# Writing the attention mix back into PSUM before its split, and chaining GpSimd's split pieces

### Which function is being tuned?

```python
# for each of the two layers
qh = (LN(x) @ wq + bq).reshape(b, q_len, 16, 128)
kh = concat((kv @ wk + bk).reshape(...), bias_k)      # one extra key
vh = concat((kv @ wv + bv).reshape(...), bias_v)      # one extra value
weights = softmax(einsum('bqhk,bthk->bhqt', qh, kh) / sqrt(128))
ctx = einsum('bhqt,bthk->bqhk', weights, vh).reshape(b, q_len, 16 * 128)
x = x + ctx @ wo + bo
```

### What does the change do?

The tile `mix_full` is gone. `mix_second` writes the full value over the second half of `x_ps` in PSUM, and `mix_lo` reads it there, so its operands are one PSUM tile and one SBUF tile, where before both were in SBUF. TensorE may overwrite `x_ps` for the next pair only when `mix_lo` has read it (`x_lo` in place of `mix_ready`), and `mix_second` no longer waits for the `mix_lo` of the pair before. Separately, GpSimd counts a semaphore up at the end of each of the first three pieces of a split and waits for it before it issues the next piece.

```diff
-        spread, mix_sum, v_add, mix_full = (c_raw[:, i * 2 * QN:(i + 1) * 2 * QN].rearrange("p (a q) -> p a q", a=2) for i in range(4))
+        spread, mix_sum, v_add = (c_raw[:, i * 2 * QN:(i + 1) * 2 * QN].rearrange("p (a q) -> p a q", a=2) for i in range(3))

             def split_lo(n, half):
                 pool.wait_ge(w_hi[half], n)
                 s = n % SLOTS[half]
                 for piece in range(LO_PIECES):
                     at = slice(piece * HALF // LO_PIECES, (piece + 1) * HALF // LO_PIECES)
                     ins = nc.gpsimd.tensor_tensor(wS[half][:, s, LO, at], raw[half][:, n % RAW_SLOTS, at], wS[half][:, s, HI, at].bitcast(F32),
                                                   ALU.subtract)
+                    if piece + 1 < LO_PIECES:
+                        link(ins)
                 ins.then_inc(w_lo[half], 1)

             def mix_second(n):
-                if n > 1:
-                    dve.wait_ge(x_lo, n - 1)
                 dve.wait_ge(first_term_ready, n)
-                nc.vector.tensor_tensor(mix_full, x_ps[:, :, 1], mix_sum, ALU.add).then_inc(mix_ready, 1)
+                nc.vector.tensor_tensor(x_ps[:, :, 1], x_ps[:, :, 1], mix_sum, ALU.add).then_inc(mix_ready, 1)

             def mix_lo(n):
                 dve.wait_ge(mix_ready, n)
                 dve.wait_ge(x_hi, n)
-                nc.vector.tensor_tensor(mixS[:, LO], mix_full, mixS[:, HI].bitcast(F32), ALU.subtract).then_inc(x_lo, 1)
+                nc.vector.tensor_tensor(mixS[:, LO], x_ps[:, :, 1], mixS[:, HI].bitcast(F32), ALU.subtract).then_inc(x_lo, 1)

             def head_outputs(n):
                 pe.wait_ge(w_lo[1], n)
                 if n > 1:
-                    pe.wait_ge(mix_ready, n - 1)
+                    pe.wait_ge(x_lo, n - 1)
```

### What did one profiled run look like?

The page is one execution under the profiler, slowest core; times in us unless marked ns, Lnnn a source line. Parts: engine busy times, 40 slices in busy tenths (PEclk is TensorE's granted clock), DMA queues, the critical chain, the costliest instruction groups (busy, mean ns, idle before and its releaser), DMA issues.

```text
span 225.8 us, 5512 instructions; the slowest of 8 cores (223.4 to 225.8 us)
## 1 busy us (share of the span) xinstructions
PE 212.9 (94%) x1398; PEld 189.1 (84%) x1398; DVE 169.9 (75%) x379; ACT 144.6 (64%) x303; POOL 144.5 (64%) x222
## 2 busy tenths in 40 slices
PE   6599999999799999999999899999999999999995
PEld 4399868799588999999898688998898999978785
DVE  1344667989999979687937779999999978795432
ACT  3445685677668767677836656588778765764430
POOL 1036589979968976665960894468998866083410
PEclk9758999999999999999999999999999999999889
DMA  5976896476594353626300046926443022000000
GB/s 124 278 278 140 223 327 181 115 226 204 150 205 142 130 170 97 204 59 237 93 12 0 0 108 194 271 109 144 137 163 96 3 95 74 22 1 0 3 0 23
DMA packets 9247, 28.44 MB, mean 126 GB/s; under 512 B 1153, under 2 KB 1921, under 8 KB 9218
## 3 DMA queue, kind: packets, MB, share of 16 engines
q1 hardware_dynamic: 9218, 28.10, 42.7%
HBM read 27.96 MB, written 0.13 MB: 124 GB/s over the span
## 4 chain that ended last, share of the span: by engine, by line
PE 81%; DVE 7%; issue 4%; DMA 3%; ACT 2%; SPq 1%; DVEq 0%; ACTq 0%
PE scores_ps L922 17%; PE cmix_ps L1054 17%; PE g_ps L922 9%; PE x_ps L1065 7%; PE pT_ps L1027 6%; PE q_bank L922 6%; PE pT_ps L922 4%; PE cmix_ps L922 4%; DMA raw_vo<-weights 3%; PE q_bank L1131 2%; PE x_ps L922 2%; DVE cT_raw L710 1%; PE q_bank L948 1%; PE pT_ps L1249 1%; PE pT_ps L1035 1%
## 5 line engine op out<-in xcount | busy, mean ns | idle before, releaser
L335 POOL TENSOR_TENSOR w_kq_parts<-raw_kq,w_kq_parts 128x256 fp32r<-128x256 f32 x72 | 51.4, 746 | 28.0 <-ACT w_kq_parts L443 27.2
L335 POOL TENSOR_TENSOR w_vo_parts<-raw_vo,w_vo_parts 128x256 fp32r<-128x256 f32 x72 | 54.0, 784 | 17.4 <-ACT w_vo_parts L443 16.7
L1054 PE MATMUL cmix_ps<-probsT,c_parts 128*128 128x256 f32 x384 | 49.8, 284 | 0.1
L1054 PEld LDWEIGHTS cmix_ps<-probsT,c_parts 128*128 128x128 f32 x384 | 47.5, 191 | 0.4 <-issue 0.3
L471 ACT ACTIVATE cT_raw<-scores_ps,softmax_stats 128x512 f32<-128x512 f32 x33 | 22.7, 689 | 11.6 <-DVE softmax_stats L697 9.4
L486 ACT ACTIVATE probsT<-pT_ps 128x512 fp32r<-128x512 f32 (+1 forms) x34 | 18.4, 584 | 12.2 <-PE pT_ps L1027 11.9
L688 DVE TENSOR_REDUCE softmax_stats<-scores_ps 128x1 f32<-128x512 f32 x33 | 22.5, 681 | 2.9 <-PE scores_ps L922 2.4
L719 DVE TENSOR_TENSOR probsT<-pT_ps,probsT 128x512 fp32r<-128x512 f32 (+1 forms) x34 | 21.3, 665 | 1.0 <-ACT probsT L486 0.2
L1027 PE MATMUL pT_ps<-ident,cT_raw 128*128 128x128 f32 x132 | 19.4, 276 | 2.2 <-DVE x L747 0.8
L1027 PEld LDWEIGHTS pT_ps<-ident,cT_raw 128*128 128x128 f32 x132 | 14.7, 141 | 5.9 <-issue 5.0
L443 ACT ACTIVATE w_kq_parts<-raw_kq 128x1024 fp32r<-128x1024 f32 x18 | 19.1, 1064 | 0.6 <-PE q_bank L922 0.6
(11 more groups left out here) (155 smaller groups left out, 431.5 us busy)
## 6 DMA issues: line engine op xcount, KB each, us to landing
raw_vo<-weights SPq DMA_DIRECT2D x19, 512.0 KB, 4.8
raw_kq<-weights SPq DMA_DIRECT2D x18, 512.0 KB, 6.0
pair_rows_sb<-pair_rows SPq DMA_DIRECT2D x16, 384.0 KB, 5.5
raw_kq<-weights SPq DMA_DIRECT2D x2, 256.0 KB, 4.1
cT_raw<-cT SPq DMA_DIRECT2D x1, 512.0 KB, 8.1
c_raw<-c_rows SPq DMA_DIRECT2D x1, 512.0 KB, 6.9
stage_bias<-stage_bias_rows SPq DMA_DIRECT2D x3, 128.0 KB, 7.6
xT_raw<-xT SPq DMA_DIRECT2D x1, 128.0 KB, 2.6
```

Of the source, the lines that this page charges most:

```text
L335: ins = nc.gpsimd.tensor_tensor(wS[half][:, s, LO, at], raw[half][:, n % RAW_SLOTS, at], wS[half][:, s, HI, at].bitcast(F32), ALU.subtract)
L1054: ins = nc.tensor.matmul(cmix_ps[:, j], cS[:, s, c, j * P:(j + 1) * P], probsT[:, part, c], start=(c == 0 and (part, s) == (HI, LO)), stop ...
```

### How long did it take before?

| what | value |
|---|---|
| time, median of 3 runs (lowest to highest) | 227.41 us (227.29 to 229.01) |
| profiled execution: time; span of its slowest core | 227.32 us; 225.8 us |
| TensorE matmul (PE) busy | 212.9 us, 94% |
| VectorE (DVE) busy | 169.9 us, 75% |
| ScalarE (ACT) busy | 144.6 us, 64% |
| GpSimd (POOL) busy | 144.5 us, 64% |
| GpSimd in `split_lo`, 144 pieces | 51.4 + 54.0 us |
| VectorE in `mix_lo`, 16 times | 13.5 us |

### Faster or slower?

Change in run time: +1.1%.

The kernel became slower: 230.69 us, median of 5 runs, where before it took 227.41 us. The ratio is 1.0108, with a 95% interval of 1.0071 to 1.0146. (A time here is the median over all runs, and a ratio compares only undisturbed runs, so a time and its ratio need not agree.)

What follows compares the result with a forecast made beforehand. The prediction took TensorE, its matmuls busy for 94% of the span, to bound the kernel. A 1.19 us wait plus most of three waits near 0.41 us gave 1.5 us: 227.4 - 1.5 = 225.9 us, range 224.3 to 227.8.

Steps and rivals of the forecast that it cites:

- 108 links of perhaps 0.1 us each, which fits: GpSimd's 108 waits between split pieces add perhaps 0.1 us each, 11 us; six near 41 us add 0.6 us, which fits.
- TensorE never waits for a split: TensorE's use of GpSimd's splits: it waits for none; the thinnest slack is about 1 us, for spread weights near 41 us.
- Gaps keep the stall from moving: Gaps between GpSimd's chained pieces let VectorE's other SBUF operations slip in, so the stall should not move to the next one.
- The write-back gains 1.5 us: Low part with one PSUM operand: about 0.42 us each, 6.8 us of VectorE's time back, 1.5 us of it on the path.
- The strongest way to be slower: Links cost 0.3 us or more, GpSimd lags at both layers' starts, TensorE waits 1 to 2 us in each: about 229 us; slower by over 1%: 0.09.
- The new wait of the head outputs costs nothing: Head outputs' added wait for the low part costs nothing, since the output product before them already waits for it.

### Why was the prediction wrong?

The prediction was 225.9 us (224.3 to 227.8), a gain of 1.5 us; the kernel took 230.69 us, and its ratio to before is 1.0108.

**The main cause is the chaining of GpSimd's pieces.** With the chaining alone the kernel took 231.59 us, 1.7% more than before (1.0124 to 1.0223); with the write-back into PSUM alone the ratio was 0.997 (0.992 to 1.002), no change that can be told. The second layer, taken as the stretch between the layer-norm transposes before and after it, shows it: 87.5 us before in every core, 86.3 us in six of the eight with the write-back alone, 90.1 us in every core with the chaining alone, 89.7 us in every core with both. So the chaining costs 2.6 us there on the kernel before and 3.4 us on top of the write-back, and the write-back wins 1.2 us alone but only 0.4 us beside the chaining.

**"108 links of perhaps 0.1 us each, which fits": the step that failed.** The prediction took 0.1 us for a link (a completion wait between two pieces), found room for six of them near 41 us, and took "TensorE never waits for a split" from the kernel before as if it would last. A link cost 0.12 to 0.18 us: a split of four pieces went from 2.82 to 3.37 us, so that 108 links at 0.18 us are by estimate 19 us and not 11. GpSimd's busy share stayed at 64%, because it waits within a link without counting as busy. Even near 41 us the room was used up: the eight pieces took 0.74 us more, they also started later, and TensorE waited 0.29 us for the spread weights behind them in six of the eight cores. Two other places had less room:

- Ahead of the second layer's loop over the pairs of heads TensorE had used two splits 0.29 and 0.15 us after they were done, and now waited 1.13 and 0.64 us for them. With the chaining only ahead of both layers' loops that layer's stretch was 87.15 us, 0.8 us above the write-back alone: part of those waits replaces others. The first layer, ahead of whose loop seven of these ten splits stand, took 95.1 us against 93.0 (median of the cores).
- Within the loops nothing waits for a split directly. There the later and longer GpSimd work lies beside VectorE's scaling of the probabilities, which has all its operands in SBUF: it grew from 17.0 us to 22 us, and TensorE's transposes waited for it (about 0.2 us, in two or three of the second layer's eight pairs) and for the addition behind it (0.41 us, in three). With the chaining only there the stretch was 88.9 us, 2.6 us above the write-back alone, and 1.6 us of that are these waits. The first layer took 93.7 us against 93.0.

So in the second layer the loops are the larger part, in the first the splits ahead of them. The whole kernel took 228.91 us with the chaining only in the loops (ratio 1.0047, 1.001 to 1.0084) and 229.54 us with it only ahead of them (1.0083, 1.0053 to 1.0114), so that neither part is shown to be the larger there.

**"Gaps keep the stall from moving."** This was right of the low part: with the chaining alone, and both its operands in SBUF, it took at most 934 ns where it had taken up to 2390. But the scaling, as the timeline reads, then runs beside the pieces instead of after them: the median of one went from 486 to 767 ns in core 0 with both parts of the change. With about the same extra time for GpSimd as an unbroken run of work, and no chaining, the loss was larger: a two-element operation took 6.85 us, and the ratio was 1.056 (1.0487 to 1.0634). So the gaps are not needed for a loss, but that run does not show that they cost nothing. How the loops' 2.6 us divides between GpSimd ending later and VectorE starting beside it stays open.

The Trainium skill, "SBUF — State Buffer", section "Who interferes with whom", says that a VectorE instruction with at most one SBUF input, outside the two-port modes, does not contend with GpSimd, that one with two SBUF inputs contends with a GpSimd instruction that reads SBUF, and that the order of issue decides which of the two blocks. The trace agrees on the first two: with one operand in PSUM the low part took 414 to 427 ns, with two in SBUF up to 2390 ns. On the third it agrees only in part. In the kernel before most low parts took at most 1.02 us, a wait of no more than one piece of 0.74 us; but in seven of the eight cores one of the 16 took about 2.4 us, beside several pieces that followed each other.

**"The write-back gains 1.5 us": the mechanism right, the size too large.** The low part fell to 0.42 us each, as forecast, 6.7 us less of VectorE's time in all. Alone the write-back moved the time by less than can be told from none. A core's mean span did fall, from 224.1 to 222.9 us, but the slowest core sets the time, and its span fell only from 226.2 to 225.6 us. In single cores the stall moved to another operation with its operands in SBUF: in one, two elements took 1.79 us and TensorE waited 1.09 us for the scaling behind; in another, an addition took 2.88 us and TensorE waited 1.26 us. In a third the clock fell, and its second layer took 89.7 us instead of 86.3.

**"The strongest way to be slower", a link of 0.3 us or more and GpSimd behind at the start of both layers, 229 us,** had the right engine, but set the bar too high, since 0.18 us was enough, and it left the loops out. Its chance was put at 0.09 with the cost of a link guessed and not measured.

**"The new wait of the head outputs costs nothing" held:** with the write-back alone the second layer was faster, and no such wait is among those that the traces name for TensorE, with the chaining or without.

### What carries over to other kernels?

A completion wait between instructions of one engine is paid at every one (0.12 to 0.18 us here), and shows as idle time, not as busy time: multiply its measured cost along each stretch and compare it with the slack of every consumer, not with the engine's average share. Freeing one instruction from a conflict can hand the conflict to the next one that has it; look in the trace for which that is before counting the gain. A stretch between two fixed instructions that every core agrees on (87.5 against 89.7 us here) separates causes that the time of the slowest core blurs. But it speaks only for what lies in it: here it left out seven of the ten splits ahead of the loops, and made the loops look like the larger part of the loss.

### What did the runs show of the hardware that was not expected?

An instruction of VectorE with two elements for each partition and all operands in SBUF was held for 6.85 us, through an unbroken run of more than ten GpSimd instructions of about 0.7 us, and ended with the run. Such holds are not the rule: in the kernel before, the low part had both operands in SBUF and GpSimd's pieces followed each other as closely, yet only one of 16 low parts took about 2.4 us, in seven of the eight cores, and all others at most 1.02 us. What decides between the two was not tested.

In the kernel with the write-back alone, one core's TensorE fell to the lower clock within the second layer. These are windows of that core: length, busy time (and instructions) of PE, PEld, DVE, ACT and POOL, granted clock, DMA share, GB/s.

```profile
164.00:168.00 4.00, 4.00 (x36) 4.00 (x35) 3.78 (x11) 3.21 (x9) 4.00 (x8) 1.00 0.18 69
168.00:171.00 3.00, 2.65 (x18) 2.12 (x16) 2.79 (x5) 2.56 (x6) 2.39 (x4) 1.00 0.24 55
171.00:173.00 2.00, 1.02 (x6) 0.65 (x7) 2.00 (x4) 0.64 (x2) 2.00 (x4) 1.00 0.48 184
173.00:174.00 1.00, 1.00 (x8) 0.82 (x7) 1.00 (x3) 0.55 (x2) 1.00 (x3) 0.82 0.02 8
174.00:177.00 3.00, 3.00 (x16) 3.00 (x16) 3.00 (x9) 2.21 (x5) 1.81 (x4) 0.50 0.00 0
177.00:178.00 1.00, 1.00 (x10) 1.00 (x11) 0.78 (x3) 0.69 (x3) 1.00 (x2) 0.97 0.00 0
```

TensorE was busy 1.02 us of the 2.00 us from 171 to 173 us, waiting for VectorE; then the granted clock stood at 0.50 (1.2 GHz) from 174 to 177 us. That core's stretch was 89.7 us where six others had 86.3 us; one of them was busy throughout the same windows and kept the full clock. So here a few waits of half a microsecond, close together, were followed by a loss longer than themselves; that they caused it was not tested.
